# ln_w copied into a PSUM bank for centring, and all turned ffn tiles in the other bank of the pair

**Trace summary.** The page is one execution under the profiler, slowest core; times in us unless marked ns, Lnnn a source line. Parts: engine busy times, 40 slices in busy tenths (PEclk is TensorE's granted clock), DMA queues, the critical chain, the costliest instruction groups (busy, mean ns, idle before and its releaser), DMA issues.

```text
span 121.7 us, 1899 instructions
## 1 busy us (share of the span) xinstructions
PE 117.5 (97%) x568; PEld 95.4 (78%) x568; DVE 94.9 (78%) x190; ACT 85.8 (71%) x183; POOL 96.5 (79%) x111
## 2 busy tenths in 40 slices
PE   7999999999999999999999999999999999999980
PEld 6478888888887988878889888878888888888870
DVE  0178989987996995699957992998859948988991
ACT  3454899999999979267998794469997972245200
POOL 2249999929079989999985999994748999999970
PEclk9999999999999999999999999999999999999999
DMA  3999699743562320027761302557000013220045
GB/s 104 338 337 342 195 404 370 257 143 107 137 187 108 96 76 5 3 104 270 270 218 32 140 5 86 169 176 240 18 0 5 5 57 115 86 86 0 0 153 192
DMA packets 10109, 17.15 MB, mean 141 GB/s; under 512 B 1522, under 2 KB 2036, under 8 KB 10100
## 3 DMA queue, kind: packets, MB, share of 16 engines
q1 hardware_dynamic: 9808, 16.78, 40.4%
q10 hardware_dynamic: 292, 0.26, 0.7%
HBM read 12.59 MB, written 4.19 MB: 138 GB/s over the span
## 4 chain that ended last, share of the span: by engine, by line
PE 96%; DVE 2%; issue 0%
PE ps_y L446 37%; PE ps_ffn L459 23%; PE ps_score L381 7%; PE ps_turn L413 6%; PE ps_score L413 3%; PE ps_score L536 3%; PE ps_y L413 3%; PE ps_ffn L348 2%; PE ps_turn L333 2%; PE ps_y L404 2%; PE ps_ffn L404 2%; PE ps_score L390 1%; PE ps_turn L381 1%; PE ps_y L528 1%; PE ps_ffn L475 1%; PE ps_ffn L357 1%
## 5 line engine op out<-in xcount | busy, mean ns | idle before, releaser
L951 POOL TENSOR_TENSOR xt_lo<-xt_raw,xt_hi 128x512 fp32r<-128x512 f32 x16 | 22.0, 1380 | 5.6 <-ACT xt_hi L587 3.2
L446 PE MATMUL ps_y<-pt_hi,xt_hi 128*128 128x512 f32 x64 | 18.0, 402 | 0.0
L446 PE MATMUL ps_y<-pt_hi,xt_lo 128*128 128x512 f32 x64 | 17.5, 395 | 0.0
L446 PE MATMUL ps_y<-pt_lo,xt_hi 128*128 128x512 f32 x64 | 17.5, 395 | 0.0
L459 PE MATMUL ps_ffn<-w_sign,zt_hi 128*128 128x512 f32 x60 | 17.2, 408 | 0.0
L459 PE MATMUL ps_ffn<-w_sign,zt_lo 128*128 128x512 f32 x60 | 16.5, 396 | 0.0
L575 ACT ACTIVATE prob<-ps_score,neg_max 128x512 f32<-128x512 f32 x14 | 9.5, 681 | 9.9 <-DVE neg_max L723 9.9
L446 PEld LDWEIGHTS ps_y<-pt_hi,xt_lo 128*128 128x128 f32 x64 | 12.0, 188 | 2.9
L446 PEld LDWEIGHTS ps_y<-pt_lo,xt_hi 128*128 128x128 f32 x64 | 12.0, 188 | 2.9
L790 DVE SCALAR_TENSOR_TENSOR ffn<-ps_ffn,rstd,gain 128x512 f32<-128x512 f32 x14 | 10.4, 745 | 4.6 <-PE ps_ffn L459 3.1
L446 PEld LDWEIGHTS ps_y<-pt_hi,xt_hi 128*128 128x128 f32 x64 | 11.7, 188 | 2.4
(11 more groups left out here) (192 smaller groups left out, 273.3 us busy)
## 6 DMA issues: line engine op xcount, KB each, us to landing
xt_raw<-in_x_t_dram SPq DMA_DIRECT2D x16, 256.0 KB, 2.9
ctx_sb<-in_ctx_t_dram SPq DMA_DIRECT2D x8, 256.0 KB, 5.1
x_sb<-in_x_dram SPq DMA_DIRECT2D x8, 256.0 KB, 4.6
ctx_sb<-in_x_dram SPq DMA_DIRECT2D x8, 256.0 KB, 5.7
out_dram<-x SPq DMA_DIRECT2D x8, 256.0 KB, 2.0
out_dram<-ctx_sb SPq DMA_DIRECT2D x7, 256.0 KB, 2.0
w_raw<-in_weight_t_dram SPq DMA_DIRECT2D x4, 256.0 KB, 6.9
ln_w<-in_ln_weight_dram SPq DMA_DIRECT2D x1, 256.0 KB, 5.8
```

The source lines that it names most:

```text
L446: mm = pe.matmul(ps_y[t % 2][:, :], lhs[:, t, k, :], rhs[:, k, :], start=(k == 0 and i == 0), stop=(k == KN - 1 and i == 2))
L951: nc.gpsimd.tensor_tensor(xt_lo[:, t, :, :], xt_raw[:, t, :, :], xt_hi[:, t, :, :].bitcast(f32), ALU.subtract).then_inc(xt_lo_done, 1)
```

**Starting point.**

- time, median of 3 runs: 122.81 us (122.59 to 123.12)
- span of the profiled execution: 121.7 us
- TensorE busy (matmul): 117.5 us, 97%
- VectorE busy: 94.9 us, 78%
- ScalarE busy: 85.8 us, 71%
- GpSimd busy: 96.5 us, 79%
- granted TensorE clock: 1.000
- chain that ended last: PE 96%, DVE 2%, issue 0%
- TensorE idle before a turned ffn tile: 0.3 us, once, until centring (L764) was done
- centring (L764), 16 times: 0.73 to 1.90 us; x8 median 0.810, x8 median 1.494
- scaling (L790) with one PSUM operand, x14: mean 0.745 us
- rounding a turned tile (L623), x16: mean 0.593 us

**Reference program.**

```python
_layernorm(x) = (x - mean) / sqrt(var + 1e-5)

# attention over the feature axis: energy is 512 x 512
query  = einsum('bnc,dc->bnd', ctx, Wq) + bq          # d = 128
key    = einsum('bnc,dc->bnd', ctx, Wk) + bk
attention = softmax(einsum('bnd,bmd->bnm', query, key), axis=-1)
x = x + tanh(g_xattn[0]) * einsum('bln,bmn->blm', _layernorm(x), attention)

# ffn on the layer norm of the new x
u  = _layernorm(x)
xn = (u - mean(u)) * rsqrt(var(u) + 1e-5) * ln_weight + ln_bias
out = einsum('bsk,ok->bso', xn, sign(weight)) * max(abs(weight))
x = x + tanh(g_ffn[0]) * (out * gamma + beta)
```

**Patch.** After the last use of ps_turn[1] by a projection, ScalarE copies the row vector ln_w (spread over 128 partitions) into it, and centring reads it from there. The copy stands in ScalarE's order behind the sign of the weight. All turned ffn tiles go to ps_turn[0], so each turn waits until the low part of the tile before has been taken. ln_w gets a semaphore of its own for its load.

```diff
--- before.py
+++ after.py
@@ -132,6 +132,8 @@
         gates_in = sem("gates_in")
         w_in = [sem(f"w_in{k}") for k in range(KN)]
         rows_in = sem("rows_in")
+        ln_w_in = sem("ln_w_in")
+        ln_w_moved = sem("ln_w_moved")
         swap_in = sem("swap_in")
         table_done = sem("table_done")
         x_in = [[sem(f"x_in{i}_{t}") for t in range(T)] for i in range(2)]
@@ -266,9 +268,9 @@
                 load_xt(0, t)
             for k in range(KN):
                 sp.dma_start(w_raw[:, k, :], weight_t[k * P:(k + 1) * P, :]).then_inc(w_in[k], 16)
-            for row, dst in ((ln_weight, ln_w), (gamma, gain), (beta, shift)):
+            for row, dst, arrived in ((ln_weight, ln_w, ln_w_in), (gamma, gain, rows_in), (beta, shift, rows_in)):
                 sp.dma_start(dst[:, :], row.rearrange("(a n) -> a n", a=1).broadcast_to([P, N]))\
-                  .then_inc(rows_in, 16)
+                  .then_inc(arrived, 16)
 
             sp.wait_ge(proj_ready, 3)
             sp.wait_ge(ctx_lo_done, 1)
@@ -427,7 +429,9 @@
             def turn_ffn(b, t):
 
                 pe.wait_ge(zw_done, T * b + t + 1)
-                turn(ps_turn[t % 2], zw[:, t, :], zt_ready)
+                if T * b + t > 0:
+                    pe.wait_ge(zt_lo_done, T * b + t)
+                turn(ps_turn[0], zw[:, t, :], zt_ready)
 
             def attend(b, t):
                 if t == 0:
@@ -621,7 +625,7 @@
             def turned_ffn_hi(b, t):
                 act.wait_ge(zt_ready, T * b + t + 1)
                 nc.scalar.activation(zt_hi[:, t % 2, :, :],
-                                     ps_turn[t % 2][:, :].rearrange("p (k m) -> p k m", k=KN), ACT.Copy)\
+                                     ps_turn[0][:, :].rearrange("p (k m) -> p k m", k=KN), ACT.Copy)\
                          .then_inc(zt_hi_done, 1)
 
             def back(b):
@@ -698,6 +702,9 @@
             for k in range(KN):
                 act.wait_ge(w_in[k], 16)
             nc.scalar.activation(w_sign[:, :, :], w_raw[:, :, :], ACT.Sign).then_inc(sign_done, 1)
+            act.wait_ge(ln_w_in, 16)
+            act.wait_ge(proj_lo, 8)
+            nc.scalar.activation(ps_turn[1][:, :], ln_w[:, :], ACT.Copy).then_inc(ln_w_moved, 1)
             act.wait_ge(xt_hi_done, HALF)
             for t in range(HALF, T):
                 act.wait_ge(xt_in[t], 16)
@@ -762,7 +769,7 @@
             def centre(b, t):
                 dve.wait_ge(mean2_done, T * b + t + 1)
                 nc.vector.scalar_tensor_tensor(out=zw[:, t, :], in0=x1_buf[b % 2][:, t, :], scalar=neg_mean2[:, t:t + 1],
-                                               in1=ln_w[:, :], op0=ALU.add, op1=ALU.mult)\
+                                               in1=ps_turn[1][:, :], op0=ALU.add, op1=ALU.mult)\
                          .then_inc(zw_done, 1)
 
             def turned_prob_lo(b, t):
@@ -774,7 +781,7 @@
             def turned_ffn_lo(b, t):
                 dve.wait_ge(zt_hi_done, T * b + t + 1)
                 nc.vector.tensor_tensor(zt_lo[:, t % 2, :, :],
-                                        ps_turn[t % 2][:, :].rearrange("p (k m) -> p k m", k=KN),
+                                        ps_turn[0][:, :].rearrange("p (k m) -> p k m", k=KN),
                                         zt_hi[:, t % 2, :, :].bitcast(f32), ALU.subtract).then_inc(zt_lo_done, 1)
 
             def scale_ffn(b, t):
@@ -820,6 +827,7 @@
                     nc.vector.tensor_reduce(w_scale[:, :], ps_ffn[0][:, :P], AX.X, ALU.max).then_inc(scale_done, 1)
                     dve.wait_ge(scale_done, 1)
                     dve.wait_ge(tanh_done, 2)
+                    dve.wait_ge(rows_in, 32)
                     nc.vector.tensor_scalar(gain[:, :], gain[:, :], w_scale[:, 0:1], tanh_g[:, 1:2],
                                             ALU.mult, ALU.mult).then_inc(gain_done, 1)
                 row_max(b + 1, 3)
@@ -938,7 +946,7 @@
             add_y(0, 0)
             weight_max(1)
             mean_x1(0, 0)
-            dve.wait_ge(rows_in, 48)
+            dve.wait_ge(ln_w_moved, 1)
             centre(0, 0)
             for b in range(B - 1):
                 back(b)
@@ -1066,7 +1074,7 @@
                                     lnb[:, :, :P // 2].bitcast(f32), ALU.subtract).then_inc(lnb_done, 1)
             for t in range(HALF, T):
                 split_xt(0, t)
-            pool.wait_ge(rows_in, 48)
+            pool.wait_ge(rows_in, 32)
             nc.gpsimd.tensor_scalar(shift[:, :], shift[:, :], tanh_g[:, 1:2], 1.0, ALU.mult, ALU.mult)\
                      .then_inc(shift_done, 1)
             pool.wait_ge(ffn_evac, 1)
```

**Estimate beforehand.** The prediction took TensorE as the bound, busy 117.5 of 121.7 us. New waits of 1.7 (batch 0), 0.65 (batch 1) and 0.5 (batch 2) summed to +2.85 us, giving 125.6 us, range 124.2 to 126.6.

**Outcome.** The kernel now needs 2.0% more time.

| | before | changed |
|---|---|---|
| time, median | 123.10 us (6 runs) | 125.88 us (6 runs) |
| span of the profiled execution | 121.7 us | 123.9 us |
| ratio | | 1.0204, 95% interval 1.0168 to 1.0240 |

A forecast was written before the change was run, and what follows sets the result against it.

The forecast's parts named there:

- VectorE's saving pays nothing: Whole kernel: TensorE stands idle almost nowhere, so VectorE work taken away gives back little, while a new TensorE wait counts in full.
- The price of faster centring, 0.75 us: VectorE's centring with ln_w in PSUM: about 0.75 us each instead of 0.73 to 1.90, off the path but for 0.3 us.
- The step on batches 1 and 2: Turned tile 1 waits until VectorE has read tile 0 out of the shared bank: +0.65 us in batch 1, +0.5 in batch 2.
- The term of batch 0: Copy behind the sign starts centring 1.2 us late, so the subtraction and tile 1's weight load come later: +1.7 us.
- The 0.3 us to be had back: TensorE's one idle wait, at one turned tile, taken as the only part of centring on the path: 0.3 us.
- No wait in the last batch: Last batch's turned tiles: the read-out ends before the next turn, so nothing is added.
- The strongest way to the other side: Shorter centring lets read-outs come before the turns; only the 0.3 us is left, 122.5 us; no own chance, faster overall 2%.

**Why the prediction was right, and where its terms were off.**

**The main cause.** The changed kernel is slower because TensorE, busy for 117.5 of 121.7 us before, now waits three times for VectorE to empty the one bank of turned tiles: once in each of batches 0, 1 and 2, between tile 0 and tile 1, for 1.31 + 0.54 + 0.52 = 2.37 us. The time rose by 2.5 us (ratio 1.0204, 1.0168 to 1.0240). With only the sharing put into the kernel before, no copy and ln_w in SBUF, it was 2.85 us slower (ratio 1.0232, 1.0186 to 1.0278). With the sharing taken out of the changed kernel and the copy moved to an idle stretch of ScalarE, the time was that of before (ratio 1.0009, 0.9985 to 1.0033). With the sharing taken out and the copy left in its early place it was 0.9 us above before (0.6 to 1.2), of which the trace shows 0.57 us at a bank that this variant reuses, and 0.3 us stays open.

**That VectorE's saving pays nothing: right.** The prediction held that TensorE sets the time. In the changed kernel VectorE got 7.2 us and GpSimd 4.5 us of busy time back; the kernel without the shared bank and with the copy late saved 6.0 and 3.8 us of them and took 123.15 us against 123.05. The saved time became idle time: in the changed kernel VectorE idled 13.6 us before it added the attention's result to x (7.3 before) and 3.4 us before the low parts (1.5 before).

**The price of faster centring, 0.75 us: right.** All 16 took 0.73 to 0.75 us, against 0.73 to 1.90. The long ones of before overlap GpSimd, as this stretch of the timeline of before shows, and after it one of the changed kernel with the same overlap:

```profile
77.71 1.30 POOL L968 TENSOR_TENSOR ctx_sb<-ctx_sb,ffn 128x512 f32<-128x512 f32 x1
77.75 1.81 DVE L764 SCALAR_TENSOR_TENSOR zw<-x,neg_mean,ln_w 128x512 f32<-128x512 f32 x1
...
78.96 1.75 POOL L951 TENSOR_TENSOR xt_lo<-xt_raw,xt_hi 128x512 fp32r<-128x512 f32 x1
```

```profile
53.82 1.30 POOL L959 TENSOR_TENSOR xt_lo<-xt_raw,xt_hi 128x512 fp32r<-128x512 f32 x1
53.85 0.75 DVE L771 SCALAR_TENSOR_TENSOR zw<-ctx_sb,neg_mean,ps_turn 128x512 f32<-128x512 f32 x1
```

In the kernel before, centring ends 0.55 us after the GpSimd operation that began just before it (79.56 against 79.01). So do all ten centrings of before that took over 0.8 us: each ends 0.54 to 0.56 us after a 128x512 tensor_tensor of GpSimd; the other six, 0.73 to 0.75 us long, overlap none. The next GpSimd operation here, begun while centring ran, is 1.75 us long instead of 1.30. With one operand in PSUM neither is stretched: GpSimd's xt_lo went from a mean of 1.38 to 1.30 us. The Trainium skill, page "SBUF — State Buffer", section "Who interferes with whom", says that a VectorE instruction with two SBUF inputs contends with a GpSimd instruction that reads SBUF, over an exclusive lock, and that one with at most one SBUF input does not (outside the 2-port modes). The trace agrees in both directions: centring is stretched where GpSimd came first, GpSimd where centring did.

**The step on batches 1 and 2: the mechanism right, the sizes near.** Forecast for tile 1's wait for the shared bank was +0.65 in batch 1 and +0.5 in batch 2; measured were 0.54 and 0.52. In batch 1 the subtraction did hang on TensorE's own scores of the next batch: it starts 2.94 us after tile 0's turn, 2.95 before, though centring takes half the time. The 0.11 too much comes from reading the loss from load to load, as told below for batch 0. In batch 2 two errors met, so that the close hit is partly luck: from matmul to matmul the wait would have been 0.77 and not 0.85, and faster centring brought the subtraction forward by 0.25 us (from 3.22 to 2.97 us behind the turn) and not by 0.35.

**The term of batch 0 was mis-sized: forecast +1.7, measured 1.31.** The forecast let the copy delay centring, and through the row max, the exponentials and the rounding of tile 0 the subtraction that frees the bank. The chain was as told: VectorE idled 1.27 us for the copy behind the sign, and everything behind it in order was late. Two things were too dear. First, the forecast set the new start of the weight load against the old start of the weight load. A load that isn't held runs ahead of its matmul (32.58 and 32.81 before, 0.23 us), one released by the wait does not (33.83 and 33.86), so the load moves by 0.2 us more than the matmuls do: load to load grew by 1.51 us, matmul to matmul by 1.31. The Trainium skill, page "TensorE: Matmul & The Clock Gate", section "Step-by-step: what each phase is for", describes weight loads as pulled ahead of matmuls in flight; the trace agrees with 0.23 us of lead. Second, the exponentials were taken to be late by the whole 1.2 us of the centring, though before they had stood behind ScalarE's own roundings (which ended at 27.91 of before, the row max at 27.58). They came 0.96 us late, 28.50 in a trace that runs 0.26 us earlier, against 27.80. The two make the 0.4 us. With the bank still shared, but batch 0 centring from SBUF and the copy late, batch 0 cost 0.42 us, which splits the 1.31 into 0.42 for the shared bank and 0.9 for where the copy stands. This split holds for executions in which ScalarE leads TensorE by as much as in these two (4.6 us from the start of the sign to the first turned tile); with the lead at 4.1 us the shared bank alone cost 0.83 in batch 0.

**The 0.3 us to be had back: wrong, but small.** The forecast counted TensorE's one wait for centring as 0.3 us on the path, though its sum leaves it out. Before, the weight load of batch 2's tile 0 idled 0.29 us for centring. That wait is gone, but the distance from batch 1's last turn to it went only from 9.31 to 9.29 us, and the turn itself was 0.66 us long instead of 0.60, which is worth 0.05 us more (3.29 us to tile 1's turn, 3.24 where nothing waits). So 0.07 us were to be had: most of that idle time, 0.23 us, was lead that a load has over its matmul.

**No wait in the last batch: right, but given without a reason, and by no margin.** Fast centring lets the subtraction of tile 2 end at 115.69, and tile 3's load goes at 115.81, the same 0.12 us behind it as at each of the three waits. In the kernel before, that subtraction ended at 114.47, after tile 3's load at 113.66. So the step needs the PSUM read: with the sharing alone and ln_w in SBUF, tile 3's turn came 0.71 us later, behind a centring of 1.87 us.

**The strongest way to the other side** held that shorter centring would let the read-outs run ahead of the turns. It fell by the trace: all three waits stand. It had a grain of truth in batch 2, where 0.77 us with slow centring became 0.52, and in the last batch. The sum, +2.85 us forecast, was +2.5 measured, the difference being batch 0's term in the main. That the forecast of 125.6 us lies so near the measured 125.88 is partly luck: it was added to 122.81, the median of three runs, where six gave 123.10, and that made up for most of what the sum had too much.

**What to carry to other kernels.**

Where one engine is busy all the time, judge a change first by what that engine must newly wait for, and only then by what others save: sharing one buffer cost the kernel before 2.85 us, and 6 us less work on VectorE gained nothing that could be measured. When two tiles come to share a buffer, look between which two of its uses the full read-out, both readers, has to fit. Not the length of the gap alone decides: in batches 0 to 2 the 3.24 to 3.29 us between tile 0 and tile 1 were too short, as the subtraction ended 3.63 us after tile 0's turn began (batch 1, 59.33 against 55.70), while in the last batch, with no softmax of a next batch in ScalarE's and VectorE's order, it ended after 1.96 us and gaps of 2.31 us were enough. A setup copy belongs in an idle stretch of its engine; 0.58 us of work in a full stretch, with another engine waiting for it, cost 0.9 us.

**What was not expected of the hardware.**

The idle time that the profile puts ahead of a weight load is not time lost by the matmuls: 0.29 us of it was worth 0.07. The lead of a load over its matmul was 0.23 us where nothing held it and 0.03 us behind each new wait, so stalls of TensorE are to be read from matmul start to matmul start. The idle figure in the brackets (1.15, 0.38, 0.41 us) in turn understates the loss (1.31, 0.54, 0.52), as it counts from a modelled end. And centring, with both large operands in SBUF, took up to 1.90 us beside GpSimd's 128x512 tensor_tensors and never more than 0.75 with one of them in PSUM.
